# Four-piece input load, gates spread by transfers, moved weight splits and constant matmuls in a four-layer kernel

## The chip, the cores and the metric

The kernel runs on one core of one Trainium2 chip. The metric is device time in microseconds, the median over the runs of one kernel. TensorE (PE) multiplies, VectorE (DVE) and ScalarE (ACT) do elementwise work and read PSUM, GpSimd (POOL) does elementwise work on SBUF alone, and SyncE (SP) issues transfers; ACT issues some too. Each engine works through its own instructions in order and waits on semaphores.

## The reference

Sixteen sequences of 64 tokens with 128 features (1024 tokens) go through four layers. Each layer is a cross attention over a context of the same size and then a feed-forward part; both add to x, and both see x through a layer norm:

```
x = x + attention0(norm(x), ctx)            # 16 heads of 8, no projections, causal
x = x + ffn0(norm(x))                       # projection, 8 experts by position, gelu, projection, gelu
x = x + attention1(norm(x), ctx)            # projections, rotary embedding
x = x + ffn1(norm(x))                       # 16 routed experts (best 2 of 4 groups, best 4 of them) + shared
x = x + attention2(norm(x), ctx)            # one head over all 128 features ("plain")
x = x + ffn2(norm(x))                       # attention with 16 heads of 64, 8 value and 8 output experts
                                            # per head (best 2), then norm, relu layer, norm
x = x + attention3(ctx, norm(x), mask)      # projections, mask
x = x + ffn3(norm(x))                       # 16 experts, each takes its 32 best tokens
```

All is float32; the routing is by exact ranks.

## The kernel before

The 1024 tokens lie as 8 tiles (t) of 128 rows, in two halves (p) of 4 tiles. X keeps the rows in SBUF throughout. A norm is: statistics on DVE (`stats_of`), `rsqrt` as a power on POOL, `scale` on DVE into XN, `rows_to_columns` as four transposes on PE into a PSUM slot `x.n.p`, and `columns` on ACT, which copies the slot to XT. `ln_var`, `ln_rstd` and `xn_ready` count these steps for each half.

PSUM has four parts of two banks: three slots that jobs take in turn, and an accumulator (ACC). The order of all jobs is written down once, in `psum_plan`; a job waits (`take`) until the job three before it has been read, and the engines wait for a job by `wait_full` and for its readers by `wait_read`. So a job's place in that list fixes which earlier reader it waits for.

The order on each engine is written out by hand. What matters here:

- Start. SP issues X in two transfers of 64 partitions, then wk1, three small tables, wb, sel and the ranking tables. ACT issues ctxT, ctxV, rows, mask, the weights of the first feed-forward part (w_l0) and ctxR. DVE takes the norm, then adds bias and rotary tables to the two key projections of layer 1 (`k1a`, `k1b`), then copies ctxV to VX.
- An attention (`attention`, on PE, ACT and DVE, with `keys` on POOL) is a loop over t with stages shifted against each other: scores s.t, maximum and difference on DVE, exp on ACT, transposes p.t, product with V at t = 3 and on, turning back, division on DVE. `then` and `after` hook other jobs to a step t.
- Second layer's feed-forward (`hidden`, `gated`, `accumulate`; c counts 9 chunks of 128 hidden columns). G.c and U.c are products of three matmuls each (weights and x in two parts), ACT takes silu of G, DVE multiplies by U into HID1. The gates of a chunk are brought to the layout of the hidden columns by a matmul with a 0/1 matrix (`expand`, job `E1.c`) from GT, which holds the gates in three bfloat16 parts (`three_parts`, `gate_columns`); DVE multiplies HID1 by E1, and PE accumulates, L1_LAG chunks later.
- Plain attention and what follows: norm 5 (x.4), scores s2, p2, o2, norm 6 (x.5), the selection gates sg.v and sg.o. `split_qkv(hp)` divides the weights of head pair hp into two parts: ACT rounds, POOL takes the difference. On POOL the splits of pairs 0 and 1 stand between `rsqrt(5)` and `rsqrt(6)`.
- The head pairs of ffn2 use gates that SP writes to DRAM and reads back, each row to 64 partitions (`spread_outputs`). ffn3 does the same with its gates.

```
            rsqrt(4)
            rsqrt(5)
            split_qkv(0)
            split_qkv(1)
            rsqrt(6)
```

## Time and profile before

| | |
|---|---|
| time, median of 3 runs | 694.55 us (693.56 to 697.4) |
| the profiled execution | 694.61 us, its span 692.7 us |
| PE busy | 600.5 us, 87% |
| DVE busy | 484.9 us, 70% |
| POOL busy | 318.3 us, 46% |
| ACT busy | 234.9 us, 34% |
| mean granted clock of TensorE | 0.927 of 2.4 GHz |

The profile follows one execution. The span goes from its first to its last instruction; the time holds a little more around it. A busy PE is not PE at its best: the same matmuls take about twice as long while the granted clock is 0.5. By stretches, the first attention runs to about 57 us, ffn0 to 90, attention 1 to 139, ffn1 to 197, the plain attention to 222, the head pairs with their gates from there to 518, the relu layer to 552, attention 3 to 597 and ffn3 to the end.

### The profile page before, as it was taken

Reading aid. Unit: us, or ns where it says so; the run is one execution under the profiler, and the core shown is the slowest. Engines: PE = TensorE matmul, PEld = TensorE weight load, DVE = VectorE, ACT = ScalarE, POOL = GpSimd, SP = SyncE. Lnnn points to the kernel's source line nnn. Section 1 sums busy time; section 2 is a strip of 40 time slices with the busy share of each in tenths; the row PEclk is TensorE's granted clock in tenths of the full one; section 3 lists DMA queues with packets and bytes.
Section 4 is the critical chain, followed back from the end, with each engine's and each line's share of the span. In section 5 each row is a group of like instructions: output and inputs, shape, how many; then the busy total and the mean of one; then the engine's idle time right before and its main releaser. Section 6 shows DMA issues by size and latency. Waiting matters only on the chain. (4 is left out here: it accounts for less than half of the span.)

```text
span 692.7 us, 12786 instructions
## 1 busy us (share of the span) xinstructions
PE 600.5 (87%) x5205; PEld 475.6 (69%) x5205; DVE 484.9 (70%) x820; ACT 234.9 (34%) x425; POOL 318.3 (46%) x286
## 2 busy tenths in 40 slices
PE   3797969789956888899999999999997689779996
PEld 1255834567844467888888888888884525657886
DVE  3987288666566758779787888888664667467664
ACT  0373535633413343113030404040303148265540
POOL 5523145000022268969696969697807258100000
PEclk9896989969975999999999999999999889799999
DMA  9900060000000107959494958586704000007311
GB/s 278 311 18 1 2 238 2 2 0 1 1 0 0 24 20 198 242 125 258 102 256 109 255 122 222 129 215 160 198 11 182 1 1 2 1 2 303 125 61 31
DMA packets 25993, 72.89 MB, mean 105 GB/s; under 512 B 5632, under 2 KB 11504, under 8 KB 25328
## 3 DMA queue, kind: packets, MB, share of 16 engines
q1 hardware_dynamic: 23248, 65.24, 35.5%
q10 hardware_dynamic: 2688, 6.84, 3.3%
q8 instruction: 41, 0.67, 0.4%
q14 instruction: 16, 0.13, 0.1%
HBM read 66.76 MB, written 1.11 MB: 98 GB/s over the span
## 5 line engine op out<-in xcount | busy, mean ns | idle before, releaser
L1732 PEld LDWEIGHTS psum<-stage,big 128*128 128x128 f32 x1280 | 152.9, 193 | 6.4 <-issue 1.6
L1732 PE MATMUL psum<-stage,big 128*128 128x128 f32 x1280 | 155.3, 277 | 1.5 <-DVE big L1411 1.5
L629 POOL TENSOR_TENSOR rstd<-vareps,minus_half 128x4 f32<-128x4 f32 x22 | 22.8, 1035 | 175.1 <-DVE vareps L1027 175.1
L702 POOL TENSOR_TENSOR big<-big 128x512 f32<-128x512 f32 x43 | 55.2, 1284 | 8.2 <-DVE big L1398 8.2
L1398 DVE TENSOR_TENSOR big<-psum,big 128x1024 f32<-128x1024 f32 x43 | 52.4, 1220 | 6.1 <-PE psum L1599 5.4
L1597 PE MATMUL psum<-KX_r,ctxR_sb_r 128*128 128x512 f32 x128 | 54.4, 425 | 0.0
L1599 PE MATMUL psum<-KX_r,PT_r 128*128 128x512 f32 x128 | 50.6, 395 | 0.0
L1598 PE MATMUL psum<-stage_r,PT_r 128*128 128x512 f32 x128 | 50.1, 391 | 0.0
L881 ACT ACTIVATE KX_r<-stage 128x1280 fp32r<-128x1280 f32 x8 | 10.2, 1273 | 105.5 <-DMA stage<-in_w_l 105.5
L1597 PE MATMUL psum<-PT_r,stage_r 128*128 128x512 f32 x100 | 45.2, 452 | 0.5 <-DVE PT_r L1071 0.3
L933 ACT ACTIVATE PB<-PB,rsum 128x64 f32<-128x64 f32 x128 | 31.6, 340 | 38.9 <-DVE rsum L1390 38.9
L1586 PE MATMUL psum<-consts_sb,XN 128*128 128x128 f32 x72 | 16.2, 368 | 28.6 <-DVE XN L1033 19.4
L643 POOL TENSOR_TENSOR KX<-KT,headcol 128x1024 f32<-128x1024 f32 x16 | 31.5, 1984 | 13.3 <-PE psum L1640 12.0
L1086 DVE TENSOR_REDUCE mx<-psum 128x16 f32<-128x1024 f32 x24 | 29.3, 1222 | 11.0 <-PE psum L1640 10.8
L1586 PEld LDWEIGHTS psum<-consts_sb,XN 128*128 128x128 f32 x72 | 11.5, 188 | 35.4 <-issue 24.7
L824 ACT ACTIVATE PB<-PB 128x1024 f32<-128x1024 f32 x24 | 25.4, 1060 | 25.2 <-DVE PB L1087 25.1
L696 POOL TENSOR_TENSOR QT<-QT,stage 128x1024 f32<-128x1024 f32 x8 | 19.0, 2372 | 32.6 <-DMA stage<-XT 30.2
L1654 PEld LDWEIGHTS psum<-consts_sb,PB 128*128 128x128 f32 x192 | 20.8, 141 | 18.2 <-issue 16.6
L703 POOL TENSOR_TENSOR big<-big 128x256 f32<-128x256 f32 x43 | 31.5, 733 | 3.4
L779 ACT ACTIVATE XT<-psum 128x512 f32<-128x512 f32 x14 | 8.3, 596 | 70.0 <-PE psum L1586 70.0
L1411 DVE TENSOR_TENSOR big<-psum,VX 128x1024 f32<-128x1024 f32 x16 | 19.6, 1225 | 17.8 <-PE psum L1732 17.8
L1033 DVE TENSOR_SCALAR XN<-X,meanvar,rstd 128x128 f32<-128x128 f32 x64 | 23.6, 433 | 9.8 <-POOL rstd L629 9.7
(277 smaller groups left out, 1398.6 us busy)
## 6 DMA issues: line engine op xcount, KB each, us to landing
stage<-in_w_l SPq DMA_DIRECT2D x16, 512.0 KB, 7.1
gate_ring<-kept_outputs SPq DMA_DIRECT2D x32, 256.0 KB, 8.3
VX<-kept_outputs SPq DMA_DIRECT2D x32, 256.0 KB, 4.5
stage<-in_w_l ACTq DMA_DIRECT2D x1, 4224.0 KB, 31.5
OC<-kept_outputs SPq DMA_DIRECT2D x16, 256.0 KB, 9.6
XT<-kept_outputs SPq DMA_DIRECT2D x16, 256.0 KB, 8.5
small<-kept_outputs SPq DMA_DIRECT2D x16, 256.0 KB, 7.8
PB<-kept_outputs SPq DMA_DIRECT2D x16, 256.0 KB, 6.0
```

The lines of the kernel that those rows point to most:

```text
L643: pool.tensor_tensor(KX8[t % 2], over(src, HP, 2), over(over(headcol[:, :], S, 2), 2, 1), ALU.mult)\
L702: settle(pool.tensor_tensor(yb[:, :, 0:4, :], yb[:, :, 0:4, :], yb[:, :, 4:8, :], ALU.add))
L703: settle(pool.tensor_tensor(yb[:, :, 0:2, :], yb[:, :, 0:2, :], yb[:, :, 2:4, :], ALU.add))
L824: act.activation(PB[:, t % 3, :], PB[:, t % 3, :], ACT.Exp, scale=8.0 ** -0.5)\
L933: ins = act.activation(pb, pb, ACT.Copy, scale=rsum2[:, hp % 2, g:g + 1])
L1086: settle(dve.tensor_reduce(m, sc, AX.X, ALU.max))
L1398: dve.tensor_tensor(YG[n % 3].rearrange("p (g v) -> p g v", v=64), slot(name).rearrange("p (g v) -> p g v", v=64), over(GV[:, t, 16 * hp:1 ...
L1586: ins = pe.transpose(s[:, 128 * t:128 * t + 128], XN[LN_ROWS[l]][:, 4 * p + t, :], ident)
L1597: pe.matmul(out, w[1], x[0], start=True, stop=True, skip_group_check=True)
L1598: pe.matmul(out, w[0], x[1], start=False, stop=True, skip_group_check=True)
L1599: return pe.matmul(out, w[0], x[0], start=False, stop=True, skip_group_check=True)
L1732: ins = pe.matmul(ACC[:, 128 * t:128 * t + 128], x[:, 128 * t:128 * t + 128], w, start=first and t % 4 == 0, stop=True, skip_group_check=True)
```

## The change

- X comes in four transfers (half p, 64 partitions), with one semaphore for each half; ACT issues ctxT, then waits for X and the small tables, and then issues the rest.
- Only `k1a` is projected ahead of attention 0, `k1b` at its step 1; ACT adds the biases (`second_keys`), POOL does the rotary products and sum behind its keys of attention 0. DVE copies ctxV at step 1. POOL builds the first key tile ahead of `rsqrt(0)` and the second behind the scaling.
- In attention 1, the turning of the second half's queries stays at step 1, their projections come at step 2, the second half of V at step 5.
- Second layer's feed-forward: the gates are turned as they are, in float32 (`gt1`, at c = 3), written to DRAM (`kept_gates1`), and read back by SP, each row to 64 partitions, into five buffers (SPREAD1), two transfers for each of 8 chunks; DVE multiplies HID1 by these. `expand`, `gate_columns`, `three_parts` and the jobs E1 are gone. L1_LAG is 6 instead of 4, HID1 has eight buffers instead of six.
- `split_qkv(0)` on POOL waits until s2's first half has been read; `split_qkv(1)` goes behind the selection gates on ACT, and behind SGO_lo on POOL.
- `keep_busy(name, n)` takes the slot of a job early and puts n matmuls (96 by 128 weights, 512 columns, bfloat16, constants) into it, whose result the job overwrites. It stands ahead of x.3.0 (7), x.4.0 (16), x.5.0 (12), x.6.1 (13), x.7.0 (24), at step 10 of attentions 0, 1 and 3 (8 each), and ahead of h2.0 (10): 106 matmuls. Attention 0 waits at that step for sel.

```diff
-L1_LAG = 4
+L1_LAG = 6
+GATES_TURNED = 3
 TIE = 1e-37
+FILL = {(3, 0): 7, (4, 0): 16, (5, 0): 12, (6, 1): 13, (7, 0): 24}
...
-            if t == (i == 1) and i:
-                queries(i, 1)
+            if i == 0 and t == 1:
+                job("k1b")
+            if i == 1 and t == 1:
+                columns(2, 1)
             if i == 1 and t == 2:
+                job("q1a.1", 1, 1)
+                job("q1b.1", 1, 1)
+            if i == 1 and t == 5:
                 job("v1.1", 2, 4)
+            if i == 3 and t == 0:
+                queries(3, 1)
...
-    job("k1b")
...
-        if c == L1_LAG - 1:
-            job("gt1", 1, 1)
-        if L1_LAG <= c < 8 + L1_LAG:
-            job(f"E1.{c - L1_LAG}", 2, 1)
+        if c == GATES_TURNED:
+            job("gt1")
...
+        HID1 = HID + [PB[:, 0, :], PB[:, 1, :], gate_ring[:, 0, :], gate_ring[:, 1, :]]
+        GT1 = PB[0:16, 2, :]
+        flat_v1 = VX[1][:, :, :, :, :].rearrange("p b h j d -> p (b h j d)")
+        SPREAD1 = [flat_v1[:, 0:TOK], flat_v1[:, TOK:2 * TOK], OC[:, :], ON[:, :, :].rearrange("p t n -> p (t n)"),
+                   XT[0][:, :]]
...
-            for bb in range(2):
-                sp.dma_start(X[64 * bb:64 * bb + 64, :, :], io["x"][8 * bb:8 * bb + 8].rearrange("t s d -> s t d"))\
-                    .then_inc(ld_x, 16)
+            for p in range(2):
+                for bb in range(2):
+                    at = 8 * bb + 4 * p
+                    sp.dma_start(X[64 * bb:64 * bb + 64, 4 * p:4 * p + 4, :],
+                                 io["x"][at:at + 4].rearrange("t s d -> s t d")).then_inc(ld_x[p], 16)
...
+            wait_read(sp, "gt1", 2)
+            sp.dma_start(kept_gates1[:, :], GT1).then_inc(l1_kept, 16)
+            sp.wait_ge(l1_kept, 16)
+            for c in range(8):
+                i = c % len(SPREAD1)
+                if c >= len(SPREAD1):
+                    sp.wait_ge(l1_gated, c - len(SPREAD1) + 1)
+                for j in range(2):
+                    sp.dma_start(SPREAD1[i][64 * j:64 * j + 64, :],
+                                 kept_gates1[2 * c + j, :].partition_broadcast(64)).then_inc(ld_spread1[i], 16)
...
-            rsqrt(0)
             pool.wait_ge(ld_small, 48)
             settle(pool.tensor_tensor(headcol[:, :], const("headof")[:, 0:HP], const("headof")[:, HP:H], ALU.add))
             pool.wait_ge(ld_ctxT, 16)
             keys(0, 0)
+            rsqrt(0)
+            pool.wait_ge(xn_ready[1], 1)
             keys(0, 1)
             attention_keys(0)
+            by_key = lambda x: x.rearrange("p (b k) -> p b k", k=S)
+            wait_read(pool, "k1a", 2)
+            settle(pool.tensor_tensor(by_key(KT[:, :]), by_key(KT[:, :]), over(const("cos1"), 16), ALU.mult))
+            wait_read(pool, "k1b", 2)
+            settle(pool.tensor_tensor(by_key(KT2), by_key(KT2), over(const("sin1"), 16), ALU.mult))
+            settle(pool.tensor_tensor(KT[:, :], KT[:, :], KT2, ALU.add))
...
+            wait_read(pool, "s2")
             split_qkv(0)
-            split_qkv(1)
...
             pool.tensor_tensor(SGO_lo, SGO, SGO_hi.bitcast(F32), ALU.subtract).then_inc(gate_lo[1], 1)
+            split_qkv(1)
...
             act.dma_start(ctxT[:, :], io["ctxT"]).then_inc(ld_ctxT, 16)
+            for p in range(2):
+                act.wait_ge(ld_x[p], 32)
+            act.wait_ge(ld_small, 48)
             act.dma_start(ctxV, io["ctxV"]).then_inc(ld_ctxV, 16)
             act.dma_start(rows[:, :], io["rows"].partition_broadcast(P)).then_inc(ld_rows, 16)
...
+            def second_keys(name, out, bias):
+
+                for p in range(2):
+                    wait_full(act, name, p + 1)
+                    act.activation(half(out, p), half(slot(name), p), ACT.Identity, bias=bias).then_inc(read(name), 1)
+
+            second_keys("k1a", KT, col("bk1"))
...
+                if c == GATES_TURNED:
+                    for p in range(2):
+                        wait_full(act, "gt1", p + 1)
+                        act.activation(half(GT1, p), half(slot("gt1"), p)[0:16], ACT.Copy).then_inc(read("gt1"), 1)
 
             load_table(ACT.Exp)
             wait_full(act, "U.8")
+            act.wait_ge(l1_gated, 4)
...
+                if c >= 8:
+                    dve.wait_ge(acc_full, ACC_COUNT["l1"] + c - 7)
+                dve.tensor_tensor(HID1[c % 8], SG[c % 2], slot(f"U.{c}"), ALU.mult).then_inc(read(f"U.{c}"), 1)
 
             def gated(c):
 
-                wait_full(dve, f"E1.{c}")
+                i = c % len(SPREAD1)
+                dve.wait_ge(ld_spread1[i], 32 * (c // len(SPREAD1) + 1))
                 wait_read(dve, f"U.{c}")
-                dve.tensor_tensor(HID1[c % 6], HID1[c % 6], slot(f"E1.{c}"), ALU.mult)\
-                    .then_inc(read(f"E1.{c}"), 1)
+                dve.tensor_tensor(HID1[c % 8], HID1[c % 8], SPREAD1[i], ALU.mult).then_inc(l1_gated, 1)
...
+            def keep_busy(name, n):
+
+                s = take(pe, name)
+                for _ in range(n):
+                    pe.matmul(s[:, 0:512], sel[:, 0, :], sel[:, 0:4, :].rearrange("p k n -> p (k n)"), start=True, stop=True,
+                              skip_group_check=True)
+
             def rows_to_columns(n, p):
 
                 l = COLUMNS_OF[n]
                 name = f"x.{n}.{p}"
+                keep_busy(name, FILL.get((n, p), 0))
...
+                    if t == T + 2:
+                        keep_busy({0: "x.1.0", 1: "ot1.1", 3: "ot3.1"}[i], 8)
...
+                if c == GATES_TURNED:
                     pe.wait_ge(gates_ready, 1)
-                    gate_columns("gt1", lambda t: G3[:, t, :])
-                if c == L1_LAG:
-                    wait_read(pe, "gt1")
-                if L1_LAG <= c < 8 + L1_LAG:
-                    expand(f"E1.{c - L1_LAG}", SEL_DUO + c - L1_LAG, GT)
+                    s = take(pe, "gt1")
+                    for t in range(T):
+                        ins = pe.transpose(s[0:16, 128 * t:128 * t + 128], small[:, 384 + 16 * t:400 + 16 * t], ident)
+                        if t % 4 == 3:
+                            done(ins, "gt1")
                 u = c - L1_LAG - 1
                 if u >= 0:
-                    wait_read(pe, f"E1.{u}" if u < 8 else "U.8")
-                    accumulate(HID1[u % 6], w_l1[:, 2, u, :], u == 0, u == 8)
+                    if u < 8:
+                        pe.wait_ge(l1_gated, u + 1)
+                    else:
+                        wait_read(pe, "U.8")
+                    accumulate(HID1[u % 8], w_l1[:, 2, u, :], u == 0, u == 8)
...
+                        keep_busy("h2.0", 10)
```

## Rows read from the trace of the kernel before

**Rows 1.** the page, part 1: busy us, share of the span, instructions
```profile
PE 600.5 (87%) x5205; PEld 475.6 (69%) x5205; DVE 484.9 (70%) x820; ACT 234.9 (34%) x425; POOL 318.3 (46%) x286
```

**Rows 2.** table by stretches: busy us of each engine, granted clock, DMA
```profile
199.30:226.00 26.70, 16.65 (x58) 12.47 (x59) 17.14 (x56) 8.68 (x12) 8.76 (x5) 0.50 0.00 0
...
sum 92.70, PE 72.00 PEld 46.60 DVE 58.48 ACT 22.56 POOL 27.69; mean PE 8.00 PEld 5.18 DVE 6.50 ACT 2.51 POOL 3.08
```

**Rows 3.** timeline of the start: start us, duration us, engine, line, operation
```profile
1.17 0.44 ACTq L762 DMA_DIRECT2D big<-in_ctxV  x1
...
11.26 0.87 DVE L1022 BATCH_NORM_STATS2 stats<-X 128x6 f32<-128x128 f32 x4 [11.26 <-DMA X<-in_x]
...
12.42 1.28 ACT L779 ACT_TABLE_LOAD   x1 [12.42 <-issue]
...
23.30 1.01 PE L1635 MATMUL psum<-bmask_sb 128*128 128x512 bf16 x2 [1.05 <-DVE big L1138]
...
26.32 1.23 DVE L1086 TENSOR_REDUCE mx<-psum 128x16 f32<-128x1024 f32 x1 [1.14 <-PE psum L1640]
```

**Rows 4.** line L769's instructions, the two ctxR transfers, issue time in ns
```profile
L769 ACTq DMA_DIRECT2D ctxR_sb<-in_ctx x2: 1111/3632/6153, 5.1 to 6.2; - x2
```

**Rows 5.** DMA issues of the first 60 us, KB, us to landing
```profile
big<-in_mask ACTq DMA_DIRECT2D x2, 128.0 KB, 15.7
```

**Rows 6.** timeline, end of attention 1 and the second layer's experts
```profile
132.43 0.64 PE L1667 MATMUL psum<-PT,VX 128*18 128x64 f32 x32
...
148.29 0.77 PE L1597 MATMUL psum<-PT_r,stage_r 128*128 128x512 f32 x1
...
159.59 0.23 DVE L1186 CAST G<-small 128x128 bf16<-128x128 f32 x1
...
167.70 0.61 PE L1727 MATMUL psum<-GT,sel_sb 96*128 96x512 bf16 x2
...
168.15 1.95 PE L1732 MATMUL psum<-stage,KX 128*128 128x128 f32 x16
...
190.00 5.52 PE L1732 MATMUL psum<-stage,KX 128*128 128x128 f32 x48
...
194.67 0.69 DVE L1064 TENSOR_TENSOR X<-X,psum 128x512 f32<-128x512 f32 x1 [3.25 <-PE psum L1732]
```

**Rows 7.** timeline, end of attention 0 and first expert matmuls
```profile
56.52 1.06 PE L1667 MATMUL psum<-PT,VX 128*18 128x64 f32 x32 [2.75 <-DVE ON L1096]
...
65.26 3.75 PE L1775 MATMUL psum<-big,stage 128*128 128x128 f32 x16 [0.87 <-ACT big L858]
```

**Rows 8.** timeline around the plain attention and its two norms
```profile
201.72 3.68 DVE L1033 TENSOR_SCALAR XN<-X,meanvar,rstd 128x128 f32<-128x128 f32 x4 [1.12 <-POOL rstd L629]
...
216.04 2.89 POOL L681 TENSOR_TENSOR stage_r<-stage,KX_r 128x1280 fp32r<-128x1280 f32 x1 [10.72 <-ACT KX_r L881]
...
221.27 1.09 PE L1586 MATMUL psum<-consts_sb,XN 128*128 128x128 f32 x4 [4.33 <-DVE XN L1033]
```

**Rows 9.** timeline, PE behind waits, relu layer to last experts
```profile
528.16 0.66 PE L1586 MATMUL psum<-consts_sb,XN 128*128 128x128 f32 x4 [3.31 <-DVE VX L1116]
...
530.07 8.67 PE L2006 MATMUL psum<-XT,wb_sb 128*128 128x512 f32 x16 [1.25 <-DVE VX L1116]
...
551.79 1.09 PE L1586 MATMUL psum<-consts_sb,XN 128*128 128x128 f32 x4 [5.91 <-DVE XN L1033]
...
590.98 0.64 PE L1667 MATMUL psum<-PT,VX 128*18 128x64 f32 x32
...
611.38 0.51 PE L1597 MATMUL psum<-XN_r,stage_r 128*128 128x512 f32 x1 [2.58 <-DVE ON_r L1519]
```

**Rows 10.** timeline, start of attention 1
```profile
99.62 1.05 PE L1586 MATMUL psum<-consts_sb,XN 128*128 128x128 f32 x4 [3.56 <-DVE VX L1116]
...
111.18 1.23 DVE L1086 TENSOR_REDUCE mx<-psum 128x16 f32<-128x1024 f32 x1
```

**Rows 11.** DMA issues of the whole span: a spread of the last layer
```profile
VX<-kept_gates SPq DMA_DIRECT2D x8, 512.0 KB, 5.2
```

More of the change, by code:

```diff
@@ L414, in build @@
         maskI = big[:, 1, 0:512].bitcast(I32).rearrange("p (t k) -> p t k", t=T)
-        ld_x = sem("ld_x")
+        ld_x = [sem(f"ld_x{p}") for p in range(2)]
         ld_small = sem("ld_small")
@@ L461, in build @@
         gates_ready = sem("gates_ready")
+        l1_kept = sem("l1_kept")
+        ld_spread1 = [sem(f"ld_spread1.{i}") for i in range(len(SPREAD1))]
+        l1_gated = sem("l1_gated")
         ff_hi = sem("ff_hi")
@@ L1309, in _ @@
             settle(dve.reciprocal(wsum, wsum))
-            settle(dve.tensor_tensor(gates, gates, over(wsum, 16, 2), ALU.mult))
-            three_parts(gates, lambda i: G3[:, :, 16 * i:16 * i + 16], 16, rest)
+            dve.tensor_tensor(gates, gates, over(wsum, 16, 2), ALU.mult).then_inc(gates_ready, 1)
             for c in range(2, 9 + L1_LAG):
@@ L1714, in attention_out @@
                 project_outputs(i, 1)
-            def gate_columns(name, src):
-                s = take(pe, name)[0:96, 0:512].bitcast(BF16)
-                for t in range(T):
-                    ins = pe.transpose(s[:, 128 * t:128 * t + 128], src(t), identb)
-                done(ins, name)
-            def expand(name, k, gates):
-                s = take(pe, name)
-                for p in range(2):
-                    done(pe.matmul(half(s, p), sel[:, k, :], half(gates, p), start=True, stop=True), name)
             def accumulate(x, w, first, last):
@@ L1743, in _ @@
             project("k1a", wk1[:, 0:128], ctxT)
-            project("k1b", wk1[:, 128:256], ctxT)
             pe.wait_ge(ld_small, 48)
@@ L1801, in _, with second_half_queries @@
             project_values(1, weight("wv1"), [0])
-            attention(1, QT, lambda p: pe.wait_ge(q_ready, p + 1), None, (1, lambda: wait_read(pe, "v1.1", 4)),
-                      {1: lambda: half_queries(2, 1, both), 2: lambda: project_values(1, weight("wv1"), [1])})
+            def second_half_queries():
+                columns_there(2, 1)
+                for name, part in both:
+                    s = take(pe, f"{name}.1")
+                    done(pe.matmul(s[:, 0:512], weight(part), half(XT[0], 1), start=True, stop=True), f"{name}.1")
+            attention(1, QT, lambda p: pe.wait_ge(q_ready, p + 1), None,
+                      (1, {4 * n: lambda n=n: wait_read(pe, f"v1.{n}", 4) for n in range(2)}),
+                      {1: lambda: rows_to_columns(2, 1), 2: second_half_queries,
+                       5: lambda: project_values(1, weight("wv1"), [1])})
             attention_out(1)
```

64 lines of the change are left out of this document (26 added, 38 removed).

## The prediction

> **What bounds the kernel now.** I read the page first, then a table by stretches for TensorE's clock, then the timeline around each place that the diff touches. The page [rows 1] has PE busy 87% of 692.7 us and DVE 70%, but that is an average over unlike stages: through the head pairs, from 277 us on, PE hardly rests, and the diff leaves them alone. The table [rows 2] collects what is different: 92.7 us in nine stretches where the granted clock is 0.5, that is 1.2 instead of 2.4 GHz. PE is busy 72 of them, so at most 36 us can come from the clock, and less where another engine sets the pace. Each follows some microseconds in which PE stood still or worked thinly, mostly behind a norm (statistics on DVE, the power on POOL, scaling on DVE, then PE's transposes). The rest that can be won lies in three chains: the start, the second layer's experts, and the norms around the plain attention.
>
> The profiled execution took 694.6 us, its span 692.7 and 1.9 around it; the median of the runs shown is 694.55, so the sum made against 694.6 holds for both.
>
> **Start.** Before, X is there at 11.26 and the first reduction of scores is at 26.32 [rows 3]. Afterwards X, ctxT and the small tables are 1.48 MB; at the 277 GB/s of the first 17 us, behind 0.7 of issue and some 1.5 of flight, I estimate them near 8 us and the norm's end near 13. What is late next is ACT. It now has to remove k1a from PSUM and to turn the columns, and it issues its transfers before that, in program order. From ctxV to the first ctxR its issues took 3.9 us (1.17 to 5.1) and the two ctxR 1.1 and 6.2, up to the table load at 12.42 [rows 3, 4]. Begun at 8, they end at 19.2 if that repeats, at 14 if both ctxR take what the faster did. Add the table load 1.3, two evictions of 0.7, one turn of 0.6, and 3.0 from the mask matmuls at 23.30 to the reduction [rows 3]: first reduction at 20.3 to 25.5, which is -6 to -0.8. I take -3, nearer the block of 6.2, which is what the row shows. Against it, the copy of V (1.4 us), which lay beside PE before, enters DVE's queue in the attention: +0.7 (0 to +1.4). The three POOL steps on K (some 2.1 each) lie in POOL's idle time before the next power, with 3 us to spare; without that cover they delay the first norm of the next part. Term **-2.3** (-6 to +0.6).
>
> The Trainium skill (DMA: Bandwidth & Descriptors, "Queues, rings and completion order") says that each DMA engine goes round the queue rows that have work, a packet at a time. That the two mask loads of 128 KB landed in a median of 15.7 us [rows 5], beside large transfers on the other queue, agrees. By it ctxV, rows and mask would share with wb and sel, and ACT would come free at the late end: this term would be -0.1, the whole sum 677.5.
>
> **Constant matmuls.** At the full clock two matmuls of this shape take 0.45 to the next start (167.70 to 168.15), 0.22 each; at the half level a pair takes 1.01 against 0.61 [rows 3, 6], some 0.43 each. Each group stands ahead of a wait, so what counts is the idle time there.
> - End of attention 0, 8: 1.8 us in an idle 2.75 [rows 7], free; without that cover +1.8. If the clock stays, PE's pieces from 56.52 to the first expert matmuls at 65.26 nearly halve (two fp32 groups of 2 us among them): 62.7 for 65.26, and another 1.0 in the group of 3.75. **-3.5** (-4 to +0.5).
> - End of attention 1, 8: PE has no idle time ahead of 132.43 [rows 6], which feeds the last outputs and the norm: +1.7 on the path. Seven ahead of x.3.0: 1.5 in an idle 1.9, free. If the clock holds through the router, 148.29 comes 1.6 earlier, and the 14 half-clock matmuls behind it [rows 6] give 2.6: -4.2.
> - Sixteen ahead of x.4.0: 3.5 in an idle 3.8. Twelve ahead of x.5.0: 2.6, in an idle 4.33 [rows 8] that shrinks (below).
> - Thirteen ahead of x.6.1: they take that PSUM slot first, so they start when DVE has read v3.0, at 528.16 [rows 9], behind the wait and not in it: +2.8. The next group (530.07) had waited for v3.1 anyway; it comes at 531.6, and its 8.67 us [rows 9] become 6.9 at the full clock. **0** (-0.3 to +1.5).
> - Twenty-four ahead of x.7.0: 5.2 in an idle 5.91 [rows 9]. Behind it transposes, q3, mask and scores lose 2.9, of which the second half's norm takes back 0.7: **-2.2** (-2.9 to +0.3).
> - End of attention 3, 8: no idle time ahead of 590.98 [rows 9]: +1.7; I credit 0.7 for a clock that may hold behind it. **+1.0** (-0.2 to +1.7).
> - Ten ahead of h2.0: its slot is free when ACT has read h1.0, near 609.4; 2.2 us in what is left of the idle 2.58 [rows 9], 0.2 late. The twelve matmuls that follow, most at 0.43, go at 0.23: **-1.2** (-1.6 to +0.2).
>
> **Attention 1.** x.2.1 waits 3.56 us for DVE to read v1.0 [rows 10] and still does. But s1.2 no longer queues behind both query projections, and the second half of V moves from t = 2 to t = 5. Following the slots, the reduction of s1.3 comes at 108.3 instead of 111.18 [rows 10], -2.9, of which the copy of V (1.77) is only put off. **-1.1** (-2.9 to +0.7).
>
> **Second layer's gates.** From 148.29 PE does 102 matmuls of 0.233, eight expansions of 0.45 and nine accumulations of 1.8 (5.52 for three); DVE takes their sum at 194.67 [rows 6]. The expansions go (3.6), and the way over PSUM with them. In their place: the gates, ready at 159.8 before [rows 6], come without three bfloat16 parts (1.4 us) and with the earlier clock near 156; hidden(2), turning, two copies: 159.2; a write to DRAM and the first broadcast, at most the 5.2 us that a spread of twice its size takes to land [rows 11], behind two issues: 166. SP's queue has nothing behind this wait but rows turned much later. ACT's new wait for the fourth gated product holds only the clearing of ROT, needed past 230. The lag of 6 puts the first accumulation at 169.2; PE waits 0.9 for hidden(1) and 0.7 for a gate, and turns for 0.6. End at 188.8 for 195.5, without the +1.7: -6.7, of which 4.2 is the clock above and 2.5 the gates. With the +1.7, **-5.0** (-6.7, if the fill hides, to +2, if the clock falls and the spreads are 3 late).
>
> **Plain attention.** POOL's split of head pair 0 ran from 202.4 beside the scaling of 201.72, which took 3.68 us [rows 8] where the one before took 1.1. Behind s2 it starts after the scaling: -2.6 on the chain. The second split held POOL from 216.04 for 2.89 [rows 8], and the power for x.5.0 had its input at 216.0. It goes behind SGO_lo, where POOL idles 2.4; 0.5 more is covered until the scores of 251: another -1.9. At the half clock the twelve matmuls then miss their shorter wait by 1.7, and the second projections give 0.5: -3.3 in all. At the full clock (here 26.7 us, PE busy 16.65 at the half level [rows 2]) transposes, scores and products give 3 more, the fill fits and x.5.0 comes at 214: -7.6. Nothing in the trace says which; I take the middle, **-5.0** (-7.6 to -2.8).
>
> **Sum.** -2.3 - 3.5 - 1.1 - 5.0 - 5.0 - 0 - 2.2 + 1.0 - 1.2 = -19.3: 694.6 becomes **675.3 us**. All low ends together give 662, all high ends 699.
>
> **Rivals.**
> - *The clock falls all the same*: the groups end before the thin part begins. For it: those in attentions 1 and 3 stand behind a busy stretch, where nothing was idle. Against it: those ahead of x.3.0, x.4.0 and x.7.0 fill nearly all of their wait. Then only the queues pay (start 2.3, attention 1.1, gates 2.5, splits 4.5), less groups on the path (1.7 + 1.7 + 1.5 + 1.7): -3.8, **690.8**. Chance 0.13.
> - *Everything holds and ACT's issues don't block.* Start -6, plain attention -7.6, experts -6.7: **667**. For it: at 8 us ctxT has left the queue. Against it: the issue of 6.2 [rows 4]. Chance 0.17.
> - *The spreads don't keep up.* 4.2 MB in 16 broadcasts have to flow between 161 and 180; if each pair takes twice the 2 us that this needs, the accumulations end at 200 instead of 189: **686**. Against it: a spread of twice the size lands in 5.2 us [rows 11]. Chance 0.08.
> - *Slower: the groups run at 1.2 GHz and stand on the path.* If the level has fallen before a group begins, the 106 matmuls cost 0.43 each, 45.6 us, against idle times of 19.5 in all (2.75, 1.9, 3.8, 2.6, 5.9, 2.6): +26, against 10.4 from queues and splits: **710**. For it: the half level around x.5.0. Against it: PE was at the full level as each of the other waits began. Chance 0.04.
>
> **How the numbers follow.** The forecast has 0.58. The range takes in the second and third rivals and stops short of the first: **664 to 689**. A change of 0.5% (3.5 us) is about what a measurement can tell from none; below 691.1 is faster, and that holds for the forecast, the second and third rivals and half of the first: 0.89 faster, 0.07 within, 0.04 slower.
>
> **What would show it.** The profile after must have the first reduction near 23 us with ACT's issues just ahead; a granted clock of 1.0 in the parts that stand at 56 to 69, 141 to 154 and 550 to 560 now; no group for L1727, and the experts' sum 55 to 58 us behind the last outputs of attention 1 (62 now, 132.43 to 194.67); a scaling of 1.1 us beside no split; x.5.0 15 to 18 us behind x.4.0 instead of 21.9. It is wrong if the half-level stretches still sum to 70 us or more, if DVE waits for ld_spread1, or if the start has not moved.

## The result, and the profile after

The kernel after took 688.5 us (median of 9 runs, 680.64 to 693.66), the kernel before beside it 695.18. The ratio, taken without the two slowest runs of the kernel after (692.68 and 693.66; the other seven have a median of 685.25), is 0.9865 with an interval of 0.9838 to 0.9891. So it is faster, by 1.35%, which is some 9.4 us. The forecast was 675.3 in a range of 664 to 689. The direction held, and the range by 0.5 us at its upper end; the gain is less than half of the 19.3 us summed up. The profiled execution is the median run itself: it took 688.5 us, 6.1 less than the profiled one of before, in a span of 686.7. The runs lie in 13 us, where those of before lie in 4, so a stretch of one profile can differ by microseconds from the same stretch of another execution.

PE's busy time, the page's first part, hardly moved [rows 1], but 28.0 us of it are now the 106 constant matmuls (a line of the page's fifth part). The mean granted clock rose from 0.927 to 0.959.

```profile
PE 603.6 (88%) x5295; PEld 472.9 (69%) x5295; DVE 479.6 (70%) x809; ACT 237.6 (35%) x430; POOL 325.3 (47%) x289
...
L1619 PE MATMUL psum<-sel_sb 96*128 96x512 bf16 x106 | 28.0, 420 | 3.9 <-DVE VX L1160 3.3
```

So the question is which stretches got shorter. The table is worked out from starts in the timelines: each row runs from the landmark above it to its own, so a column adds up to the last landmark. "None" is the changed kernel without any constant matmuls; "late", "values" and "best" are further experiments below. The stretch from the first reduction of attention 0 to x.1.0, the second row, is called the body of attention 0 in what follows. The mixture is the first feed-forward part with its experts.

| stretch, us, up to | before | after | none | late | values | best |
|---|---|---|---|---|---|---|
| first reduction of attention 0 | 26.32 | 26.77 | 25.25 | 17.47 | 16.86 | 17.40 |
| x.1.0, turned input of the mixture | 32.23 | 38.90 | 36.38 | 36.49 | 32.05 | 32.05 |
| second expert matmuls (L1786 before, L1822 after, L1825 in the last two) | 10.25 | 8.29 | 10.24 | 6.96 | 6.96 | 6.95 |
| first reduction of attention 1 | 26.59 | 26.55 | 26.52 | 26.55 | 26.56 | 26.56 |
| last four outputs of attention 1, first one turned | 37.61 | 39.09 | 38.75 | 39.10 | 39.04 | 36.89 |
| x.3.0, input of the second layer's experts | 6.20 | 7.26 | 6.20 | 7.27 | 7.27 | 6.20 |
| x.4.0, input of the plain attention | 60.14 | 56.28 | 57.18 | 56.75 | 55.67 | 55.14 |
| x.5.0, the norm behind it | 21.93 | 14.53 | 14.96 | 14.52 | 14.53 | 14.52 |
| x.6.0, behind the head pairs | 302.93 | 300.71 | 302.16 | 300.19 | 301.23 | 302.11 |
| x.7.0, input of attention 3 | 27.59 | 30.35 | 28.91 | 30.62 | 30.61 | 28.39 |
| first reduction of attention 3 | 7.79 | 5.93 | 7.79 | 5.93 | 5.93 | 5.92 |
| last four outputs of attention 3, first one turned | 31.97 | 33.70 | 33.85 | 35.05 | 35.07 | 31.99 |
| x.8.0 | 6.15 | 6.14 | 6.14 | 6.14 | 6.14 | 6.14 |
| last work of the timeline | 90.01 | 87.47 | 89.84 | 87.17 | 87.17 | 88.21 |

The head pairs, which no edit touches, scatter between 299.9 and 302.9 over all kernels; their 2.2 us between before and after is taken for no effect.

Start of the kernel after, timeline (start, duration, engine, line, operation, in brackets the idle time before and what ended it), against [rows 3, 4]:

```profile
6.18 0.87 DVE L1066 BATCH_NORM_STATS2 stats<-X 128x6 f32<-128x128 f32 x4 [6.18 <-DMA X<-in_x]
...
10.97 7.48 ACTq L803 DMA_DIRECT2D stage<-in_w_l  x1
18.48 2.01 ACTq L805 DMA_DIRECT2D ctxR_sb<-in_ctx  x2
20.52 1.28 ACT L883 ACT_TABLE_LOAD   x1 [20.52 <-issue]
...
23.62 1.03 PE L1679 MATMUL psum<-bmask_sb 128*128 128x512 bf16 x2 [8.37 <-ACT XT L815]
...
26.77 1.23 DVE L1130 TENSOR_REDUCE mx<-psum 128x16 f32<-128x1024 f32 x1 [12.69 <-PE psum L1684]
```

X is there 5 us earlier, as forecast, and nothing comes of it: ACT's queue stands 7.48 us in one issue, PE waits 8.37 for ACT, DVE 12.69 for PE. ACT's issues from ctxV on took 11.8 us in all (8.71 to 20.49), where they took 11.2 before (1.17 to 12.38).

Inside attention 0 of the kernel after, timeline:

```profile
31.56 2.99 DVE L1247 COPY VX<-big 64x1024 f32<-64x1024 f32 x2
...
31.76 2.24 POOL L669 TENSOR_TENSOR KX<-ctxT_sb,headcol 128x1024 f32<-128x1024 f32 x1 [1.29 <-PE psum L1684]
...
37.21 1.94 PE L1700 MATMUL psum<-consts_sb,PB 128*128 128x128 f32 x8 [2.90 <-DVE PB L1131]
...
47.28 2.36 POOL L695 TENSOR_TENSOR KT<-KT,consts_sb 128x1024 f32<-128x1024 f32 x1
...
48.38 1.41 DVE L1144 TENSOR_TENSOR X<-X,ON 128x128 f32<-128x128 f32 x1
...
52.17 2.39 POOL L698 TENSOR_TENSOR KT<-KT,big 128x1024 f32<-128x1024 f32 x1
...
52.71 2.00 DVE L1144 TENSOR_TENSOR X<-X,ON 128x128 f32<-128x128 f32 x1
```

The copy of V takes 2.99 us beside a POOL step. PE then waits 2.90 and works at the half level, a granted clock of 0.5 (eight transposes in 1.94; 1.06 at the full one). DVE's adds into X take 1.41 and 2.00 beside POOL's rotation, and 0.29 elsewhere.

Experiments 3 and 7 below leave everything up to the end of attention 0 as it is in the kernel after (experiment 3 apart from the eight constant matmuls there), and in their executions both halves of the copy had begun before the POOL step did. Timeline of experiment 3:

```profile
30.32 1.38 DVE L1247 COPY VX<-big 64x1024 f32<-64x1024 f32 x2
...
31.12 1.09 PE L1700 MATMUL psum<-consts_sb,PB 128*128 128x128 f32 x8
31.32 2.14 POOL L669 TENSOR_TENSOR KX<-ctxT_sb,headcol 128x1024 f32<-128x1024 f32 x1 [1.46 <-PE psum L1684]
```

The copy takes 1.38 in both, the body 36.37 and 35.82 instead of 38.90, and x.1.0 comes at 61.63 and 63.64 instead of 65.67. So 2 to 4 us of this profile's start belong to its own execution.

Second layer of the kernel after, timeline, against [rows 6]:

```profile
144.45 2.58 PE L1619 MATMUL psum<-sel_sb 96*128 96x512 bf16 x7
...
155.39 0.50 PE L1641 MATMUL psum<-PT_r,stage_r 128*128 128x512 f32 x1 [0.42 <-DVE PT_r L1115]
...
168.97 0.33 SPq L587 DMA_DIRECT2D kept_gates<-PB  x1
...
179.32 0.94 PE L1765 MATMUL psum<-stage,KX 128*128 128x128 f32 x7
...
191.46 1.23 DVE L1319 TENSOR_TENSOR gate_ring<-gate_ring,OC 128x1024 f32<-128x1024 f32 x1 [0.41 <-DMA OC<-kept_gates]
...
198.48 0.69 DVE L1108 TENSOR_TENSOR X<-X,psum 128x512 f32<-128x512 f32 x1 [5.80 <-PE psum L1765]
```

The group of seven takes 2.58 instead of 1.5: the level fell in it (granted clock 0.73 from 143 to 158). The experts' sum comes 43.1 behind the second G/U group (155.39), 46.4 before; one wait for a spread, 0.41, is left.

Plain attention of the kernel after, timeline, then its row in a table by stretches (busy us of PE, PEld, DVE, ACT, POOL, granted clock, DMA), against [rows 8] and [rows 2]:

```profile
205.52 1.12 DVE L1077 TENSOR_SCALAR XN<-X,meanvar,rstd 128x128 f32<-128x128 f32 x4 [1.12 <-POOL rstd L655]
...
208.22 2.89 POOL L713 TENSOR_TENSOR stage_r<-stage,KX_r 128x1280 fp32r<-128x1280 f32 x1 [2.74 <-DVE PB L1362]
...
217.67 0.63 PE L1630 MATMUL psum<-consts_sb,XN 128*128 128x128 f32 x4 [0.67 <-DVE XN L1077]
```

```profile
203.00:218.00 15.00, 10.11 (x65) 7.18 (x66) 12.10 (x45) 6.40 (x9) 4.91 (x3) 1.00 0.00 1
```

The scaling is back at 1.12 from 3.68, and the clock is 1.00 where it was 0.50.

Behind the head pairs, timeline of the kernel after, against [rows 9]:

```profile
522.34 5.73 PE L1619 MATMUL psum<-sel_sb 96*128 96x512 bf16 x13 [3.30 <-DVE VX L1160]
...
527.86 0.95 PE L1630 MATMUL psum<-consts_sb,XN 128*128 128x128 f32 x4
...
542.66 5.35 PE L1619 MATMUL psum<-sel_sb 96*128 96x512 bf16 x24
548.73 0.63 PE L1630 MATMUL psum<-consts_sb,XN 128*128 128x128 f32 x4 [0.72 <-DVE XN L1077]
```

Thirteen matmuls ran at the half level, 0.44 each, behind the wait and in front of x.6.1.

### The profile page after: what moved, and what is told of

It is laid out like the page before. It is cut to its first block and busy times, and to the rows that moved or that the text cites. A ratio compares the mean times of both kernels' runs of the same rounds, so it can differ in the third digit from the quotient of the medians.

```text
span 686.7 us, 12984 instructions
## 1 busy us (share of the span) xinstructions
PE 603.6 (88%) x5295; PEld 472.9 (69%) x5295; DVE 479.6 (70%) x809; ACT 237.6 (35%) x430; POOL 325.3 (47%) x289
## 5 line engine op out<-in xcount | busy, mean ns | idle before, releaser
L922 ACT ACTIVATE KX_r<-stage 128x1280 fp32r<-128x1280 f32 x8 | 10.2, 1272 | 104.0 <-DMA stage<-in_w_l 104.0
L1641 PE MATMUL psum<-PT_r,stage_r 128*128 128x512 f32 x100 | 43.8, 438 | 1.8 <-DVE PT_r L1115 1.3
L1700 PEld LDWEIGHTS psum<-consts_sb,PB 128*128 128x128 f32 x192 | 22.8, 150 | 21.3 <-issue 18.7
L1700 PE MATMUL psum<-consts_sb,PB 128*128 128x128 f32 x192 | 28.0, 293 | 7.0 <-DVE PB L1131 4.1
L1619 PE MATMUL psum<-sel_sb 96*128 96x512 bf16 x106 | 28.0, 420 | 3.9 <-DVE VX L1160 3.3
L850 ACT ACTIVATE PT<-psum 128x512 f32<-128x512 f32 x48 | 26.3, 596 | 12.9 <-PE psum L1700 12.9
L1131 DVE TENSOR_TENSOR PB<-psum,mx 128x1024 f32<-128x1024 f32 x24 | 29.4, 1225 | 0.8
```

Of the source, the lines that this page charges most:

```text
L1131: dve.tensor_tensor(PB[:, t % 3, :].rearrange("p (h k) -> p h k", h=H), sc, over(m, S, 2), ALU.subtract).then_inc(read(name), 1)
L1619: pe.matmul(s[:, 0:512], sel[:, 0, :], sel[:, 0:4, :].rearrange("p k n -> p (k n)"), start=True, stop=True, skip_group_check=True)
L1641: pe.matmul(out, w[1], x[0], start=True, stop=True, skip_group_check=True)
L1700: ins = pe.transpose(s[:, c], PB[:, u % 3, c], ident)
```

## Experiments

The kernels of experiments 1 to 4 ran beside before at 694.7, those of 5 to 8 at 694.03, those of 9 to 11 at 695.05; each ratio is against before beside it. The stretches come from one profiled execution of each kernel.

**1. ACT's late loads issued by SP.**

```diff
 sp: ... bounds
+    (mask x2, w_l0, ctxR x2 issued here)
 act: ctxT; wait for x and the small tables; ctxV; rows
-    mask x2, w_l0, ctxR x2
```

> The changed kernel with five of ACT's loads (the mask in two, the weights of the first mixture, the context's rows in two) issued by SP behind its own list, so that ACT issues only the context, its values' rows and the biases; nothing else is changed. Theory A (ACT's issue of the mixture's weights, 7.48 us, with 2.01 for the two behind it, is what holds attention 0): ACT begins its table load at about 9.6 instead of 20.52, the input's columns are evicted as soon as they are turned (about 15 to 16), the first reduction starts at 17 to 19.5 instead of 26.77, and the whole is 6 to 8 us shorter than the changed kernel, about 681. Rival B (the context's values, which landed at 21.5, or the weights of the mixture, which now go out later, decide): the first reduction is early, but attention 0 or the mixture waits for them, and the end of attention 0 (65.67) moves by less than 3 us. Rival C (the issue's wait comes from all queues being full, whatever engine issues): ACT's own three issues take longer, and the first reduction stays within 2 us of 26.77.

677.22 us, ratio 0.9755 [0.9719, 0.9792], 1.1% or some 7.6 us less than after by the two ratios. Timeline:

```profile
10.27 1.28 ACT L883 ACT_TABLE_LOAD   x1 [10.27 <-DMA cols_sb<-in_cols]
11.09 10.14 SPq L555 DMA_DIRECT2D stage<-in_w_l  x1
18.57 1.22 DVE L1130 TENSOR_REDUCE mx<-psum 128x16 f32<-128x1024 f32 x1 [3.80 <-PE psum L1684]
```

Theory A: the first reduction comes 8.2 us earlier. The issue is no shorter on SP, it takes 10.14, but SP has nothing else to do. Why it takes so long was not tried: in the kernel before the same load, issued at 3.76, took 1.30. The body of attention 0 took 40.1 here and ate 1.2 of the gain.

**2. POOL's rotation behind the next two norms' roots.**

```diff
-    rotation of K (three steps)
     for p in range(2):
         rsqrt(1, [p])
         rsqrt(2, [p])
+    rotation of K (three steps)
     pool.wait_ge(xn_ready[1], 3)
```

> The changed kernel with POOL's three steps of the keys' rotation put behind the reciprocal roots of the next two norms, so that they run after attention 0. Theory A (POOL's steps on 128x1024 tiles slow DVE down while both run, and DVE bounds attention 0): DVE's adds into X fall from 1.41 and 2.00 us back to about 0.29, the body of attention 0 (first reduction to the first turned input of the next stage, 38.9 us) falls to 35 to 36, and the whole by 3 to 4 us against the changed kernel, about 685. Rival B (the body is long because TensorE ran at half level in it, DVE has slack): the adds fall, but the body stays above 38 and the whole within 1 us. Rival C: the three steps, 7.1 us, now stand where POOL prepares attention 1's keys or the second norm's root and cost 2 us or more there.

687.57 us, 0.9926 [0.989, 0.9962]: no gain against after, rather 0.6% lost. The body fell to 36.3, but the mixture (second expert matmuls to x.2.0) took 28.1 instead of 19.7. Timeline of DVE and POOL there:

```profile
69.57 2.35 POOL L698 TENSOR_TENSOR KT<-KT,consts_sb 128x1024 f32<-128x1024 f32 x1
69.64 7.45 DVE L1077 TENSOR_SCALAR XN<-XN,meanvar,rstd 128x128 f32<-128x128 f32 x4 [1.12 <-POOL rstd L655]
72.00 2.34 POOL L700 TENSOR_TENSOR big<-big,consts_sb 128x1024 f32<-128x1024 f32 x1
```

Four scalings that take 1.11 elsewhere take 7.45, about the three POOL steps. That is rival C at 8.4 us, four times its least price, and it shows the mechanism better than attention 0 did: these DVE operations don't slow down beside a POOL step, they stand until it ends. The second scaling by itself:

```profile
71.92 2.49 DVE L1077 TENSOR_SCALAR XN<-XN,meanvar,rstd 128x128 f32<-128x128 f32 x1
```

It ends at 74.41, when the POOL step of 72.00 has ended at 74.34; the first and the third end 0.08 behind a POOL step too, and the fourth, beside none, takes 0.34. An operation that began before the POOL step was not held: the first half of the copy of V in the kernel after took its 0.68.

**3. No constant matmuls.**

```diff
-FILL = {(3, 0): 7, (4, 0): 16, (5, 0): 12, (6, 1): 13, (7, 0): 24}
+FILL = {}
```

(and 0 for the 8 and the 10 of the other places)

> The changed kernel with none of the constant matmuls (all nine places: their number set to nought), everything else as it is. Theory A (the fills hold the clock only where the engine had been busy until just before: they save at the end of attention 0, ahead of the plain attention's two turned inputs, ahead of attention 3 and of the last experts, some 10 us by the shifts between the two profiles with the moved splits' part taken off, and cost 1.7, 1.0 and 2.8 at the ends of attentions 1 and 3 and ahead of the second half of the norm behind the head pairs): without them the whole is 4 to 7 us longer, 692 to 696. Rival B (the moved splits and the gates by transfers made the gain, the clock comes back by itself): within 1.5 us of the changed kernel. Rival C (the fills cost more than they save): 3 us or more shorter.

691.56 us, 0.9957 [0.994, 0.9974], against 0.9865 for after: the nine groups together are worth 0.9%, some 6 us. Theory A. Column "none" has it place by place: the group at the end of attention 0 saves 2 to 3.3, the one ahead of x.7.0 1.9 behind it, the ten at the end 2.4; those on the path cost what they last (at the end of attention 3 the stretch behind the last reduction is 9.51 with the group and 7.78 without), and of the 2.8 lost up to x.7.0 1.4 go with the group ahead of x.6.1. The rest stays open: the four kernels without that group lie at 28.0 to 28.9, before at 27.59. The second layer has 57.18 against 56.28, and 60.14 before: 3 of its 3.9 go with the gates by transfers.

**4. Three edits at the start together.**

```diff
 (edits 1 and 2, and:)
+first_values()                 # ahead of attention 0
-attention(0, {1: first_values, 7: ...
+attention(0, {7: ...
```

> Three edits at once to the changed kernel: ACT's five late loads issued by SP, POOL's rotation steps behind the next two norms' roots, and the copy of the context's values back ahead of attention 0 on DVE (where it stood before), instead of at its second step. Theory A (DVE's queue is what bounds attention 0, and the copy cost 3 us in it): the body of attention 0 is 32 to 33 us again, the first reduction starts when the copy is done, at 22 to 24 since the values land at 21 to 22 (or 18 if these land earlier), and the whole is 9 to 12 us shorter than the changed kernel, 677 to 680. Rival B (the steps of attention 0 are paced by TensorE at half level): the whole equals that of the first edit alone within 2 us. Rival C (waiting for the values ahead of attention 0 costs what it saves): the end of attention 0 is within 1 us of that with the first and second edits' gains added up and no more.

683.17 us, 0.9843 [0.982, 0.9866], 6 worse than edit 1 alone. The first reduction waited for V until 22.82; the body was 34.0; the rotation cost 5.7 in the mixture, as in experiment 2. None of the three theories came out; the copy ahead of attention 0 looks good only if V lands sooner.

**5. Rotation behind the wait for the second norm.**

```diff
     rsqrt(1, [p]); rsqrt(2, [p])     # for p in range(2)
     pool.wait_ge(xn_ready[1], 3)
+    rotation of K (three steps)
```

> The changed kernel with ACT's five late loads issued by SP, and POOL's three rotation steps moved not just behind the roots of the next two norms but behind its wait for the last half of the second of these norms. In the run with the steps ahead of that wait DVE's scalings of that half took 2.36 us and then one step of POOL each, and the mixture (first expert matmuls to the next turned input) 28.1 instead of 19.7. Theory A (DVE's scalings and adds from and to SBUF stand still while a POOL step on 128x1024 runs; behind the wait DVE is idle for 8 us): the mixture is back at 19.7, DVE's adds in attention 0 take 0.29, and the whole is 2.5 to 4 us shorter than with the loads moved alone (677), 673 to 675. Rival B (POOL's steps hold something else in the mixture): the mixture stays above 22. Rival C: the steps delay attention 1's first keys, whose first reduction comes 2 us or more later behind the turned input (6.87 now).

673.11 us, 0.9697 [0.9669, 0.9726]: theory A (column "late"). The mixture is 19.69, all eight adds into X take 0.29, and the body is 3.6 shorter than in experiment 1. Of these 2.4 are the rotation's: from the sixth to the eighth reduction every kernel with the rotation there takes 9.25 or 9.26, every one without it 6.83. The rest lies ahead of the rotation. Timeline:

```profile
61.86 1.12 DVE L1077 TENSOR_SCALAR XN<-XN,meanvar,rstd 128x128 f32<-128x128 f32 x4 [1.12 <-POOL rstd L662]
63.05 2.36 POOL L706 TENSOR_TENSOR KT<-KT,consts_sb 128x1024 f32<-128x1024 f32 x1 [1.23 <-DVE XN L1077]
63.07 2.63 DVE L1264 TENSOR_SCALAR maskB<-big 128x512 bf16<-128x512 int32 x1
```

Only the mask's operation, for which nobody waits there, now stands behind a step (2.63, 0.43 in experiment 2).

**6. Three of nine groups left.**

```diff
-FILL = {(3, 0): 7, (4, 0): 16, (5, 0): 12, (6, 1): 13, (7, 0): 24}
+FILL = {(7, 0): 24}
-if t == T + 2: keep_busy(..., 8)
+if t == T + 2 and i == 0: keep_busy("x.1.0", 8)
```

> The kernel of the run before (loads by SP, rotation late) with only three of the nine groups of constant matmuls left: the 8 at the end of attention 0, the 24 ahead of attention 3's first turned input, the 10 ahead of the last experts. Theory A (the six taken out cost or give what the run without any group showed by stage against the others: 1.7 each at the ends of attentions 1 and 3, 1.4 net ahead of the second half of the norm behind the head pairs, and -0.4 to +1 at the second layer and at the plain attention): 4 to 5 us shorter than the run before, 668 to 671. Rival B (the groups ahead of the second layer and the plain attention hold the clock, 4.2 and 3 us by the prediction): within 1 us of it or longer, by 2 to 3 at the plain attention and 4 at the second layer.

674.07 us, 0.9702 [0.968, 0.9724]: nothing gained against experiment 5, so theory A fails in its sum, which is rival B's. The ends of attentions 1 and 3 gave 2.8 and 1.7 and x.7.0 2.1, but the plain attention took 17.64 and the second layer 57.79. Rows of the tables by stretches in the plain attention, this kernel first, then the one without groups:

```profile
192.00:198.00 6.00, 4.61 (x20) 4.15 (x21) 2.87 (x5) 2.41 (x4) 2.90 (x1) 0.50 0.00 0
```

```profile
205.00:210.00 5.00, 3.53 (x27) 2.84 (x25) 3.42 (x8) 2.41 (x4) 2.90 (x1) 0.99 0.00 0
```

With no groups there, the level was back by itself in one execution (14.96) and not in the other (17.64). So the groups there are worth 0.4 or 3.1, as the level happens to go.

**7. Moved splits undone, all groups kept.**

```diff
     rsqrt(5)
-    wait_read(pool, "s2")
     split_qkv(0)
+    split_qkv(1)
     rsqrt(6)
```

(and ACT's part of pair 1 back ahead of the sigmoids)

> The changed kernel with the moves of the two splits of the head pairs' weights undone on POOL and ACT (pair 0's again without its wait for the plain attention's scores, pair 1's again right behind it on POOL and ahead of the sigmoids on ACT); all nine groups of constant matmuls stay. Theory A (the moved splits made the gain at the plain attention, 21.9 to 14.5 us from one turned input to the next, since without any group it was 14.96): 20 to 22 us again, the scaling takes 3.5 or more, and the whole is 5 to 7.5 us longer than the changed kernel. Rival B (the groups ahead of both turned inputs hold the clock and that made half of it, as the prediction's middle had it): 17 to 18.5 us, the whole 3 to 4 longer. Rival C (either is enough): below 16.

690.76 us, 0.9958 [0.9929, 0.9986]: 0.9% behind after. x.4.0 to x.5.0 took 21.95 (21.93 before), theory A. Timeline, then the stretch behind it:

```profile
200.33 2.88 POOL L713 TENSOR_TENSOR stage_r<-stage,KX_r 128x1280 fp32r<-128x1280 f32 x1 [0.29 <-ACT KX_r L921]
...
200.34 3.47 DVE L1076 TENSOR_SCALAR XN<-X,meanvar,rstd 128x128 f32<-128x128 f32 x3
```

```profile
205.00:211.00 6.00, 4.53 (x20) 4.04 (x20) 2.55 (x5) 2.34 (x4) 0.00 (x0) 0.50 0.01 3
```

The scaling stands until the split ends, PE waits, and the level falls in spite of both groups.

**8. Twelve more matmuls inside the router.**

```diff
     rows_to_columns(3, p)
+    hold(p, 3)
     columns_there(3, p)
     ... (router matmuls)
+    hold(p, 3)
     pe.wait_ge(ff_lo, ...)
```

> The second kernel of this set's first (loads by SP, rotation late, all nine groups) with twelve more constant matmuls in the router's own short waits: three behind each half's turned input and three behind each half's router matmuls. Theory A (the clock falls there because the engine works thinly between the turned input and the experts, behind the group of seven, not before it): the granted clock holds at 1.0 through the router, the stretch from the last outputs of attention 1 to the experts' end shortens by 3 to 5 us, and the whole by as much, 669 to 672. Rival B (the clock falls for what happened before, and comes back only after a long full stretch, whatever fills the router's waits): the level falls at the same place, the twelve cost 1 to 3 us. Rival C (the clock holds but the router's matmuls end no sooner, since their chain over ACT and DVE sets the pace): less than 1.5 us.

674.52 us, 0.9723 [0.9699, 0.9747], level with experiment 5. Stretch 138 to 144 of this kernel, then of experiment 5:

```profile
138.00:144.00 6.00, 5.19 (x29) 3.47 (x28) 3.67 (x13) 3.87 (x6) 0.00 (x0) 1.00 0.00 0
```

```profile
138.00:144.00 6.00, 5.31 (x19) 4.28 (x18) 1.89 (x7) 2.81 (x5) 0.00 (x0) 0.50 0.00 0
```

The clock holds, which needed matmuls in the short waits behind x.3.0 too. The stretch to x.4.0 fell from 56.75 to 54.54: 2.2, between theories A and C. Over more kernels it is less: seven with all nine groups lie between 55.67 and 57.02, three with the twelve (experiments 8, 10 and 11) between 54.53 and 55.15, 1.4 apart in the mean, which is theory C.

**9. V landed early and copied ahead of attention 0.**

```diff
+sp.wait_ge(ld_ctxV, 16)        # ahead of wb and all behind it
+first_values()                 # ahead of attention 0
-attention(0, {1: first_values, 7: ...
+attention(0, {7: ...
```

> The kernel with the loads issued by SP and the rotation late (673.1), with two edits more: SP waits for the context's values before it issues the weights, the selector and all that follows, and DVE copies the values ahead of attention 0 (after the first norm) instead of at its second step. Theory A (in the attention the copy costs three times: 2.99 us for 1.39 beside POOL's step, then TensorE waits 2.9 for the third softmax, then it falls to half level): the values land near 12, the copy ends by 16 to 17, the first reduction stays within 0.7 of 17.5, the attention's body to the next turned input falls from 36.5 to 32 to 34, and the whole by 2.5 to 4.5, 668.5 to 670.5. Rival B (the body is paced by DVE's reductions and subtractions, the copy lies beside idle time): within 1 us of 673. Rival C (the later start of 7 MB of weights delays the first expert matmuls, whose weights come last): TensorE waits for that load at 52 to 58 and the whole is not shorter.

670.93 us, 0.9657 [0.9623, 0.969] (column "values"): theory A in the stretch, while the whole gains 2.2 us by the medians or 0.4% by the ratios, whose intervals overlap. V's transfer took 3.5 us instead of 13.6, and the body is 32.05, where before had 32.23:

```profile
13.57 3.14 DVE L1248 COPY VX<-big 64x1024 f32<-64x1024 f32 x2
...
16.86 1.23 DVE L1131 TENSOR_REDUCE mx<-psum 128x16 f32<-128x1024 f32 x1
```

The copy still takes 3.14 beside a POOL step, but now beside PE's transposes and scores as well. What it had cost inside attention 0 depends on the execution: up to the fifth reduction the kernels with the copy there took 1.3 to 5.5 us more than this one, least (1.3 and 1.6) in experiments 3 and 7, where the POOL step began behind both halves' start.

**10. All of it, without the three groups on the path.**

```diff
 (experiments 8 and 9, and:)
-(6, 1): 13
-if t == T + 2: keep_busy(..., 8)
+if t == T + 2 and i == 0: keep_busy("x.1.0", 8)
```

> All that the runs so far speak for: the kernel of the run before with the twelve constant matmuls in the router's waits, and without the groups at the ends of attentions 1 and 3 and ahead of the second half of the norm behind the head pairs. Theory A (the stages add up): the stretches are those of the runs before, 1.1 less at the end of attention 1 than with its group, 2.2 less at the second layer, 2.2 less ahead of attention 3, 1.7 less at its end, so 6 to 7 us shorter than the run before, 662 to 665. Rival B (the level that a group holds at one place decides about the next one, so the stages don't add): the half level appears at places where it was not, and the sum is 3 us or less.

665.01 us, 0.9571 [0.9543, 0.9599]: 5.9 less than experiment 9, where 6 to 7 was expected. Theory A, nearly.

**11. Second half of V in attention 1 at step 6.**

```diff
-5: values(1, row("bv1"), 1, [1])
+6: values(1, row("bv1"), 1, [1])
```

(in the slots' list and in PE's program too)

> The run before with the second half of attention 1's values projected and copied at step 6 instead of step 5. Theory A (at step 5 the copy stands in DVE's queue right behind the second of two lower parts of the expert weights, 1.35 + 1.77 us, so TensorE waits 2.7 for it and falls to half level; at step 6 there is no lower part ahead of it): the last four reductions of attention 1 take 16 instead of 17.9 us, the whole 1.5 to 2.5 us shorter. Rival B (the same 1.77 is owed at any step, and TensorE waits for it as long): within 0.7 us. Rival C (the products of the second half's first tile now wait for the copy): longer by 1 to 2.

664.18 us, 0.9546 [0.951, 0.9581] (column "best"), the fastest of all and 30.9 below before. At step 5 PE waited for the copy (experiment 6, timeline):

```profile
110.52 1.13 PE L1700 MATMUL psum<-consts_sb,PB 128*128 128x128 f32 x8 [2.70 <-DVE VX L1160]
```

At step 6 that wait is gone and the stretch from the fourth to the eighth reduction of attention 1 takes 15.6 instead of 17.65. The 2.1 of the profile shows as 0.8 between the medians, inside their scatter.

## Why the prediction was wrong

- **Start, -2.3: the step that failed.** Measured in the profiled executions: +0.45 to the first reduction and +6.67 to x.1.0, +7.1 in all, 9.4 of the 13.2 us missing between the two (9.9 are missing by the ratio). In experiments 3 and 7, with the same start, it is +3.1 and +5.1, so the sign is the same and some of the size is this execution's. By the prediction's own sign, that it is wrong if the start has not moved, it failed here. It has three parts.
  - (a) The block of ACT's issues was seen and priced at 6 to 11 us behind 8. It took 11.8 behind 8.71, when the small tables had landed, and so ended at 20.5, later than both ends (14 and 19.2). The longest issue, 7.48, was the feed-forward weights', which the sum counted within 3.9; both ctxR took 2.01. The sum chose -3 inside a range up to -0.8, and the late end was near what came. The block is worth 8.2 (experiment 1). The prediction's sentence on the Trainium skill's queues had ACT free late and a total of 677.5; the trace agrees on ACT, not on the total.
  - (b) "The three POOL steps on K lie in POOL's idle time": POOL's, but DVE worked beside them. This is worth 2.4 (experiment 5).
  - (c) The copy of V was priced +0.7 from its own 1.4 us. It took 2.99 beside a POOL step, then came PE's wait and its half level. This is worth 4.4 (experiment 9) where the copy meets the step, as it did in the profile of after.

  The three come to 15.0, more than is missing, since the forecast itself left the first reduction at 23. In (b) and (c) the cover was looked up on the engine that does the work, not on the one that shares its way to SBUF. The Trainium skill (GPSIMD Engine Reference, "Key points") says that POOL shares its SBUF interfaces with VectorE and contends with DVE instructions in a two-port mode or with two SBUF inputs. The traces agree: 2.00 for 0.29 in the adds, which have two SBUF inputs, while the reductions from PSUM stay at 1.21 to 1.23. The copy and the scalings have one SBUF tile as input, and no view tells their mode; they took 2.99 for 1.38 and 7.45 for 1.11.
- **End of attention 0, -3.5:** -2.0 in the profile of after, -3.3 in all others with the group but one (8.39, experiment 4). Right; in after's own execution the half level came back for a while.
- **Attention 1, -1.1:** -0.2 in experiment 6, which has no group at its end (37.4 for 37.61). The early half gave 4.1, the copy at step 5 took 3.8 back behind DVE's lower part.
- **Second layer, -5.0:** -3.9 from x.3.0 to x.4.0, and +2.8 for the groups ahead of it by experiment 6, -1.1 in all. Of the 2.8, 1.7 come up to the turned outputs: the eight at the end of attention 1, as priced. The other 1.1 come behind them: the seven ahead of x.3.0, priced as free, took 2.58. Gates by transfers: 3.0 for 2.5, right. The clock's 4.2 failed twice: seven matmuls ahead of x.3.0 don't hold it, and held by twelve more it gives 1.4 to 2.2. That ACT and DVE pace part of those matmuls would explain it, but is not shown.
- **Plain attention, -5.0, at low end -7.6:** -7.4. The terms were right, 4.3 from the splits at the half level (17.64) and 3.1 from the clock; the middle was a choice between two cases, and the better one came.
- **x.6.1, 0:** +2.8, of which 1.4 go with the group (experiment 3). The matmuls were priced at 0.22 and took 0.44; the level had fallen before they began. **x.7.0, -2.2:** -1.9, right. **Attention 3, +1.0:** +1.7, the credit of 0.7 for the clock didn't come. **h2.0, -1.2:** -2.5 with the wider stretch, -1.8 in the fastest kernel.
- **Rivals.** "The clock falls all the same" (690.8) and "the spreads don't keep up" (686) lie nearest in time, but neither happened: the clock held at about half of the nine places, and the start lost what that gave; the spreads kept up, and no wait of DVE for one is longer than 1.35 us in any trace looked at. No execution came near 710.
- **Luck.** That the time fell inside the range owes something to two gains that the sum did not have: the better case at the plain attention, 2.4, and the 2.2 of the head pairs, which are scatter.

## What to carry to other kernels

Before work is moved into an engine's idle time, look at what its neighbour does in that stretch: a POOL step on a wide tile held DVE's copies, scalings and SBUF-to-SBUF adds until it ended, so its price is DVE's queue, not POOL's. Before a stretch of one profile is put down to an edit, look at the same stretch in other kernels that have the same code there: the body of attention 0 moved by 3 us with no edit in it. A transfer issue is an instruction: issue large loads from an engine that nobody waits for. Constant matmuls pay where they fill a wait in front of thin work and reach through all of it; behind a busy stretch, or where the level is down already, they are added to the path.

## What the runs showed beyond expectation

- One issue of a 4.2 MB load held ACT 7.48 us and SP 10.14 us in the first 21 us of two kernels, while ACT's issues of V and of the biases just before took 0.34 and 0.46.
- A load of 512 KB landed in 3.5 us with the other queue held back, in 10.2 to 13.6 with it running (nine kernels).
- The clock's level is not the same from execution to execution where PE works thinly: without groups the plain attention ran at 0.99 in one kernel and at 0.50 in the other (14.96 and 17.64 us). The changed kernel's wide scatter is in keeping with that; its other executions left no trace to show it.
